# Softmax denominators of an attention kernel: GpSimd adds three of four key chunks, and its sends stand in two blocks

### What does this kernel compute?

```python
scale = 1.0 / jnp.sqrt(jnp.asarray(dq, dtype=q.dtype))
qk = jnp.einsum('bhdq,bhdl->bhql', qh, kh) * scale
sm = jax.nn.softmax(qk, axis=-1)
ret = jnp.einsum('bhql,bhdl->bhdq', sm, vh)
ret = ret.reshape(B, Dv, Lq)
return gamma * ret
```

### What was edited?

GpSimd adds chunk 2 on to p_sum as well. The group of ones-products for chunk 2 is gone; the group for p_sum moves from the half's fourth step to right before the one for chunk 3. The semaphore p_sum_ok counts eight adds per half instead of four. The sixteen sends of an item stand at slots 61 to 68 and 77 to 84 instead of 63 to 78, and the two residual additions of GpSimd and the two writes of the row buffer by VectorE are moved.

```diff
-GPSIMD = {"rstd": 5.5, "res0": 9.25, "res1": 10.25, "lat_rstd": 25, "rstd2": 28.75, "rstd4": 38}
+GPSIMD = {"rstd": 5.5, "res0": 14.25, "res1": 15.25, "lat_rstd": 25, "rstd2": 28.75, "rstd4": 38}
...
-VECTOR_OUT = {"stats0": 10.25, "stats1": 12.75, "rows0": 16.5, "rows1": 17.75, "peak": 42.25, "top0": 43.75,
+VECTOR_OUT = {"stats0": 10.25, "stats1": 12.75, "rows0": 20, "rows1": 21, "peak": 42.25, "top0": 43.75,
...
-GPSIMD_OUT = {"rstd": 14.25, "send": 63}
+GPSIMD_OUT = {"rstd": 14.25, "send": 61}
+SENDS = (0, 1, 2, 3, 4, 5, 6, 7, 16, 17, 18, 19, 20, 21, 22, 23)
...
-TENSOR_TAIL = {"sums0": -4, "sums2": -3.5, "sums1": 0.25}
+TENSOR_TAIL = {"sums0": 0.25, "sums1": 0.25}
...
-        if "add" in core and n // H4 % C == 1:
+        if "add" in core and n // H4 % C in (1, 2):
             out.append((n + 1, 2, ("add", n)))
...
-            for n in range(HALF * dims["TOPK"] if what == "send" else 1):
-                out.append((SLOTS * (b + 1) + o + n, 5, ("disp", b, what, n)))
+            for n, later in enumerate(SENDS if what == "send" else (0,)):
+                out.append((SLOTS * (b + 1) + o + later, 5, ("disp", b, what, n)))
...
                 elif what == "sums0":
-                    w.wait_ge(p_sum_ok, H4 * (quad + 1))
+                    w.wait_ge(p_sum_ok, 2 * H4 * (quad + 1))
...
-                elif what in ("sums2", "sums1"):
-                    step = C * quad + (C - 2 if what == "sums2" else C - 1)
+                elif what == "sums1":
+                    step = C * quad + C - 1
...
                     if j < 2:
-                        w.wait_ge(p_sum_ok, H4 * quad + h + 1)
+                        w.wait_ge(p_sum_ok, 2 * H4 * quad + h + 1)
                     elif j == C - 2:
-                        w.wait_ge(sums_mid, quad + 1)
+                        w.wait_ge(p_sum_ok, 2 * H4 * quad + H4 + h + 1)
...
-                w.wait_ge(free[(n - H4) % 2], (n - H4) // 2 + 1)
                 w.wait_ge(free[n % 2], n // 2 + 1)
-                w.wait_ge(p_sum_read, quad)
-                e.tensor_tensor(p_sum[:, h, :], p_t[(step - 1) % 2][:, h, :], p_t[step % 2][:, h, :],
-                                ALU.add).then_inc(p_sum_ok, 1)
+                if j == 1:
+                    w.wait_ge(free[(n - H4) % 2], (n - H4) // 2 + 1)
+                    w.wait_ge(p_sum_read, quad)
+                    so_far = p_t[(step - 1) % 2]
+                else:
+                    w.wait_ge(p_sum_ok, 2 * H4 * quad + h + 1)
+                    so_far = p_sum
+                e.tensor_tensor(p_sum[:, h, :], so_far[:, h, :], p_t[step % 2][:, h, :], ALU.add).then_inc(p_sum_ok, 1)
```

More of the change, by code:

```diff
@@ L254, in build @@
         p_sum_read = sem("p_sum_read")
-        sums_mid = sem("sums_mid")
         rows_ok = sem("rows_ok")
@@ L720, in finish_quad @@
                         m = e.matmul(bank[h * DQ:(h + 1) * DQ, :], ones[:, 0:DQ], p_t[step % 2][:, h, :], start=False,
-                                     stop=what == "sums1")
-                    m.then_inc(done if what == "sums1" else sums_mid, 1)
+                                     stop=True)
+                    m.then_inc(done, 1)
             def dispatch(b, what, _):
@@ L1437, in add_weights @@
                 step, h = divmod(n, H4)
-                quad = step // C
-                w.wait_ge(free[(n - H4) % 2], (n - H4) // 2 + 1)
+                quad, j = divmod(step, C)
                 w.wait_ge(free[n % 2], n // 2 + 1)
-                w.wait_ge(p_sum_read, quad)
-                e.tensor_tensor(p_sum[:, h, :], p_t[(step - 1) % 2][:, h, :], p_t[step % 2][:, h, :],
-                                ALU.add).then_inc(p_sum_ok, 1)
+                if j == 1:
[6 more added lines that the diff above has]
+                e.tensor_tensor(p_sum[:, h, :], so_far[:, h, :], p_t[step % 2][:, h, :], ALU.add).then_inc(p_sum_ok, 1)
             def dispatch(b, what, place=0):
```

### What does the profiler show before the change?

One profiled execution on the slowest core, in us unless ns is written; L12 is line 12 of the kernel. 1 busy time (PEld: TensorE's weight loads), 2 busy tenths in 40 slices (PEclk: granted clock), 3 DMA queues, 4 the chain that ended last, 5 costly groups with the idle time before them and its releaser, 6 DMA issues.

```text
span 1721.9 us, 25136 instructions
## 1 busy us (share of the span) xinstructions
PE 1568.4 (91%) x8144; PEld 1009.9 (59%) x8144; DVE 1195.0 (69%) x2674; ACT 973.9 (57%) x1938; POOL 951.2 (55%) x889
## 2 busy tenths in 40 slices
PE   5889999999999999999999988169999999999995
PEld 2544454454454555454455443159988888888884
DVE  3477778778878878878888875347765656766662
ACT  3445665765665665665666545136555555555552
POOL 5121334564565555466556457746666666666665
PEclk8889999999999999999999999579999999999997
DMA  8578863463473363353343221369999999999995
GB/s 293 169 226 293 268 201 121 138 216 115 137 219 115 121 202 106 103 179 91 92 139 98 67 67 38 87 194 261 251 258 262 255 263 255 250 256 256 261 241 82
DMA packets 148337, 311.91 MB, mean 181 GB/s; under 512 B 27674, under 2 KB 37786, under 8 KB 148208
## 3 DMA queue, kind: packets, MB, share of 16 engines
q1 hardware_dynamic: 109296, 238.89, 44.5%
q0 software_dynamic: 38912, 71.43, 18.8%
HBM read 141.25 MB, written 155.91 MB: 173 GB/s over the span
## 4 chain that ended last, share of the span: by engine, by line
PE 53%; DMA 21%; issue 10%; DVE 9%; POOL 4%; ACT 1%; SPq 1%; POOLq 0%; DVEq 0%; ACTq 0%
DMA out_rows<-y_slots,row_ids 18%; PE bank L686 7%; PE bank L655 6%; PE bank L677 6%; PE bank L698 5%; PE bank L720 3%; PE bank L600 2%; DVE max_col L1192 2%; POOL slot_rows L1454 2%; PE bank L628 2%; PE bank L642 2%; DMA q_stack<-max_lo 2%; PE bank L613 2%; PE bank L579 2%; PE bank L585 2%
## 5 line engine op out<-in xcount | busy, mean ns | idle before, releaser
L1192 DVE TENSOR_REDUCE max_col<-bank 128x1 f32<-128x512 f32 x512 | 340.6, 682 | 148.8 <-PE bank L677 148.4
L956 ACT ACTIVATE p_t<-bank 128x512 f32<-128x512 f32 x512 | 294.2, 597 | 205.2 <-PE bank L686 201.2
L1501 POOL DMA_INDIRECT out_rows<-y_slots,row_ids x128 | 219.5, 1715 | 197.2 <-DMA out_rows<-y_slots,row_ids 154.8
L1454 POOL DMA_INDIRECT slot_rows<-row,slot_i x256 | 255.4, 998 | 77.0 <-issue 76.8
L686 PE MATMUL bank<-q_stack,k_stack 98*128 98x512 f32 x512 | 274.2, 538 | 9.1 <-DMA q_stack<-max_lo 4.8
L1442 POOL TENSOR_TENSOR p_sum<-p_t 128x512 f32<-128x512 f32 x128 | 167.8, 1317 | 192.2 <-ACT p_t L956 190.5
L677 PE MATMUL bank<-k_stack,q_stack 96*128 96x512 f32 x512 | 211.7, 415 | 4.4 <-DVE max_col L1192 3.9
L686 PEld LDWEIGHTS bank<-q_stack,k_stack 98*128 98x128 f32 x512 | 96.5, 189 | 194.9 <-issue 170.9
L1491 POOL TENSOR_TENSOR down_lo<-down,down_hi 96x1024 fp32r<-96x1024 f32 x64 | 188.5, 2945 | 15.6 <-DVE down_hi L1350 15.6
L1319 DVE TENSOR_TENSOR x_slots_t_lo<-bank,x_slots_t_hi 128x512 fp32r<-128x512 f32 x128 | 88.4, 690 | 153.1 <-ACT x_slots_t_hi L1008 153.0
L795 PE MATMUL bank<-gate_up_hi,x_slots_t_hi 128*128 128x384 f32 x512 | 184.6, 361 | 0.7 <-DVE x_slots_t_lo L1319 0.5
(11 more groups left out here) (178 smaller groups left out, 3141.4 us busy)
## 6 DMA issues: line engine op xcount, KB each, us to landing
gate_up<-in_gate_up SPq DMA_DIRECT2D x64, 768.0 KB, 6.5
slot_rows<-row SPq DMA_DIRECT2D x64, 577.0 KB, 6.5
x_slots<-slot_rows SPq DMA_DIRECT2D x64, 577.0 KB, 4.4
k_stack<-prob SPq DMA_DIRECT2D x192, 128.0 KB, 3.8
down<-in_down SPq DMA_DIRECT2D x64, 384.0 KB, 7.2
q_stack<-x_t SPq DMA_DIRECT2D x128, 128.0 KB, 2.4
x<-in_x SPq DMA_DIRECT2D x16, 512.0 KB, 3.3
ctx<-in_ctx SPq DMA_DIRECT2D x16, 512.0 KB, 5.3
```

What stands on the lines that cost most here:

```text
L956: e.activation(p_t[step % 2][:, h, :], psum[n % 2][:, :], ACT.Exp, scale=SCALE).then_inc(free[n % 2], 1)
L1192: e.tensor_reduce(max_col[quad % 2][:, h, c:c + 1], psum[2 + n % 2][:, :], X, ALU.max, negate=True).then_inc(free[2 + n % 2], 1)
L1454: e.indirect_dma_start(out=slots_dram, in_=rows[b % 2][:, k, :], in_offset=None, out_offset=bass.IndirectOffsetOnAxis(ap=slot_i[b % 2][:, ...
L1501: e.indirect_dma_start(out=out, out_offset=bass.IndirectOffsetOnAxis(ap=row_ids[e_ % NI][:, q, :].bitcast(U32), axis=0), in_=ye[e_ % NY][: ...
```

### What were the times without the change?

| | before |
|---|---|
| median of 3 runs | 1725.35 us |
| profiled execution | 1723.68 us |
| its span | 1721.9 us |
| TensorE busy | 1568.4 us (91%) |
| VectorE busy | 1195.0 us (69%) |
| ScalarE busy | 973.9 us (57%) |
| GpSimd busy | 951.2 us (55%) |

### Faster or slower?

The changed kernel takes 1886.33 us (median of 10 runs, 1864.34 to 1894.68) where the kernel before takes 1727.01 us (10 runs): a ratio of 1.09, 95% interval 1.0863 to 1.0937. It is 9% slower. The profiled execution took 1892.96 us, 0.4% above that median.

A forecast was written before the change was run, and what follows sets the result against it. The prediction took TensorE to set the attention part's pace: 1725 us less 44 us of removed work plus 13 us for slower VectorE additions and late adds gave 1694 us, 8 times in 10 between 1674 and 1719.

The forecast's parts named there:

- The removed work: Attention part: dropping 32 groups of ones-products saves 38 us, and fewer tiling changes 6 us, together 44 us.
- Work taken from TensorE counts nearly in full: Attention part, 60 to 1130 us: TensorE sets the pace, busy 988 of 1070 us, so removed work shortens the kernel.
- VectorE beside GpSimd: VectorE's two-operand additions, such as the residual addition, slow down beside GpSimd's; more adds hit more of them, about 5 us.
- My way to a slower kernel: Last send at slot 20 delays VectorE's row-buffer overwrite; with late adds 59 us against 44, 1740 us; slower 0.13.
- ScalarE would find its buffer free: Sends between blocks of adds: four adds (5.3 us) fit in four 2.1 us slots, so ScalarE's weight buffer is free.
- Lateness of GpSimd: GpSimd waits for row moments in the same order as its adds, so some adds come late, some 8 us.

### Why was the prediction wrong?

I forecast 1694 us (1674 to 1719), 2% faster; the kernel takes 1886 us, 9% slower. The main cause: GpSimd's additions hold up many of VectorE's operations on SBUF while they run, and VectorE stood close enough ahead of TensorE that TensorE waited for it 3.4 us twice in each item and then ran at half clock. Put alone into the kernel before, the 128 further additions made it 6.5% slower (1850.15 us); taken alone out of the changed kernel, they gave back 5.4 points of the 9 (1798.85 us). Percentages here are against the kernel before as measured beside each run.

- **The removed work was sized somewhat high.** I put the group of ones-products and its changes of tiling at 1.4 us per half, 44 us in all. Over items 5 to 14 TensorE's work, idle time and loss of clock taken off, fell by 2.1 us per item, 34 us in 16 items. With only the pieces moved the kernel took 1820.46 us, with the group taken away as well 1798.85 us: a gain of 22 us.
- **"Work taken from TensorE counts nearly in full" failed.** I read it from TensorE being busy 988 of 1070 us. It holds only while nothing TensorE waits for gets later. With the further adds in place the removal cost 1.5 points instead: the changed kernel with its three groups of ones-products back was 7.5% slower than the kernel before (1866.51 us), without the third group 9.0% (1886.33 us). The products had stood ahead of a wait, and the wait took their place.
- **VectorE beside GpSimd: 5 us forecast, the step that failed.** I knew the effect, since the residual addition had a mean of 1.18 us against 0.70, and priced it on that one instruction. VectorE was busy 86 us longer in the attention part, and above all in other instructions: layer-norm products from 0.75 to 1.57 us, a 128x64 scaling from 0.30 to 0.84, row writes from 0.54 to 0.73 and 0.84 in most items. They were cheap before since GpSimd was in its sends or idle at those points. Two changes show that it is the additions: with a memset of the same length in place of each further addition the layer-norm products took 0.75 us, and with GpSimd's two residual additions put back to their old place the scaling took 0.25. VectorE's residual addition itself became shorter, 1.18 to 0.87 us. Its 1.18 was a mean of two kinds: 16 of 32 took about 1.7 us beside GpSimd's adds, the others 0.66 to 0.69. I took a mean where the place in the order decides.
- **The loss of clock was left out.** The sum took the clock of the attention part as it was, 0.96, and had no term for it. Behind TensorE's waits of 3.4 us the granted clock was 0.50, and work takes twice its time there. That is 4.4 us per item, an estimated 70 us in 16 items, beside an estimated 130 us for the added idle time (8.15 us per item). The Trainium skill, "TensorE: Matmul & The Clock Gate", section "What's actually happening", tells of a gate that sets the array to half rate by how busy it has been; the trace agrees, in that the clock of items 5 to 14 was 1.00 throughout before and fell to 0.50 behind TensorE's waits after.
- **The moved pieces were taken as free, and cost 4.8% alone** (1820.46 us). The row writes went under the first adds of the next half: 1.2 to 1.6 and 0.8 to 1.0 us in most items instead of 0.54, and TensorE waited 2.48 us behind them. In the changed kernel this place costs less, as the writes take 0.73 and 0.84 us. My way to a slower kernel had the place right and the mechanism wrong: it named the transfer of the last send, for which VectorE waited only 12.8 us in all in the changed kernel, in the last three items, and 8.3 us before. With only the pieces moved that wait was 25.2 us, and its share there is open.
- **That ScalarE would find its buffer free was right:** it waited 1.2 us in all for the sums. Lateness of GpSimd, priced at 8 us, hurt by another path. With memsets in place of the further adds the kernel took 1862.18 us, with nothing in their place 1798.85 us, so 3.4 points stayed when the adds' reads were gone. In them VectorE waits 0.65 us for the layer norm's reciprocal root, which stands behind the memsets in GpSimd's order, and the 128x64 scaling takes 1.97 us instead of 0.25 beside a residual addition that comes late.

### What carries over to other kernels?

Before work is given to GpSimd, look up which VectorE instructions on SBUF will run at that moment and who waits for them; GpSimd's idle share says nothing on that, and the delay shows as longer durations, not as waits. Look at single instructions too, as a mean mixes those that collide with those that do not. Where one engine is 92% busy and its feeder 75%, check how much slack the feeder has at each place, since a filler removed ahead of a wait gains nothing. Price TensorE's waits with the loss of clock behind them, here half as much again (4.40 us beside 8.15 us of idle time per item).

### What was unexpected of the hardware?

- VectorE's hold-up was not smaller for tiny operations: a 128x1 operation on two SBUF operands took 0.94 instead of 0.22 us beside an addition of GpSimd, a 128x2 operation (L1143) a mean of 0.97 instead of 0.28 us.
- Not every operation was held up. Beside GpSimd's additions the layer-norm statistics of 128x512 (L1098) took 0.68 us, as without, and an addition with one operand in PSUM (L1174) 0.66.
- A memset of GpSimd of the same length left two-operand instructions of VectorE at 0.75 us. It was not without effect on others: in two items a pair of scalings of 128x64 took 0.81 us beside a memset, instead of some 0.42.
- VectorE and GpSimd slowed each other: the mean of the first adds rose from 1.317 to 1.379 us, and the three adds beside the layer-norm products took 4.61 us together, where one with no such product beside it took 1.28.
- The loss of clock did not follow the length of the waits evenly: with two waits of 3.4 us per item it was 4.40 us, with one of 3.4 and one of 1.8 us 4.12 us, with waits of at most 1.7 and 1.3 us in their places 1.48 us, and with one of 2.5 us at another place 2.75 us.
